# A first stage rearranged: context loaded already turned, the norm of x by pairs of tiles, the first convolution among the turns

**Trace summary.** How to read it: one execution, slowest core, us unless ns; L and a number is a source line. 1 busy time by engine, 2 the same in 40 slices (tenths; PEclk the granted TensorE clock), 3 DMA queues, 4 the chain that set the end, 5 groups by cost and what they waited for, 6 DMA issues and landing times.

```text
span 1143.3 us, 13422 instructions
## 1 busy us (share of the span) xinstructions
PE 1065.9 (93%) x4924; PEld 861.4 (75%) x4924; DVE 607.7 (53%) x1040; ACT 459.1 (40%) x849; POOL 608.9 (53%) x438
## 2 busy tenths in 40 slices
PE   5799998588889879899999999999999999999997
PEld 4677776455568768677678888888888888888886
DVE  5499999847875564548352352424424343342223
ACT  4454554441185535865433233223322332322231
POOL 1588996120032455211137777676775677667671
PEclk9899999789999989999999999999999999999999
DMA  8212211000011001003222222343314432232211
GB/s 303 100 56 64 56 56 28 1 1 1 1 38 38 1 6 61 1 0 143 112 84 101 69 81 92 93 155 116 113 69 141 154 114 74 99 106 88 91 48 37
DMA packets 24560, 85.49 MB, mean 75 GB/s; under 512 B 3168, under 2 KB 3824, under 8 KB 23728
## 3 DMA queue, kind: packets, MB, share of 16 engines
q1 hardware_dynamic: 22384, 80.45, 20.6%
q10 hardware_dynamic: 2112, 4.19, 1.0%
HBM read 74.85 MB, written 9.78 MB: 74 GB/s over the span
## 4 chain that ended last, share of the span: by engine, by line
PE 71%; DVE 20%; issue 4%; ACT 3%; POOL 1%; POOLq 0%; DVEq 0%; ACTq 0%
PE banks L330 22%; PE banks L331 21%; PE banks L332 21%; DVE qt L1450 6%; DVE pr L1444 6%; PE banks L325 2%; DVE pr L1446 1%; DVE stat L1469 1%; ACT xn L682 1%; DVE junk L1546 1%; ACT zt L834 1%; PE banks L1265 1%; PE banks L989 1%; PE banks L1043 1%; DVE xxl L1621 0%
## 5 line engine op out<-in xcount | busy, mean ns | idle before, releaser
L1851 DVE TENSOR_TENSOR hf<-banks,silu 128x512 f32<-128x512 f32 x132 | 91.3, 692 | 323.4 <-PE banks L332 322.2
L594 POOL TENSOR_TENSOR gul<-wst,guh 128x1280 fp32r<-128x1280 f32 x44 | 129.9, 2951 | 141.6 <-DVE guh L1734 135.7
L604 POOL TENSOR_TENSOR hl<-hf,hh 128x512 fp32r<-128x512 f32 x129 | 178.3, 1412 | 8.6 <-ACT hh L947 8.6
L989 PE MATMUL banks<-kv,strip 128*128 128x288 f32 x640 | 157.0, 409 | 4.1 <-POOL kv L495 4.1
L947 ACT ACTIVATE hh<-hf 128x512 fp32r<-128x512 f32 x132 | 83.6, 633 | 190.3 <-DVE hf L1851 190.3
L989 PEld LDWEIGHTS banks<-kv,strip 128*128 128x128 f32 x640 | 122.7, 192 | 38.3 <-issue 4.4
L945 ACT ACTIVATE silu<-banks 128x512 f32<-128x512 f32 x132 | 78.9, 598 | 167.0 <-PE banks L332 166.9
L330 PE MATMUL banks<-xf,guh 128*128 128x512 f32 x352 | 137.3, 390 | 0.8 <-POOL gul L594 0.8
L331 PE MATMUL banks<-xf,guh 128*128 128x512 f32 x352 | 137.1, 389 | 0.0
L332 PE MATMUL banks<-xf,gul 128*128 128x512 f32 x352 | 137.0, 389 | 0.0
L529 POOL TENSOR_TENSOR rstd<-vare,mhalf 128x2 f32<-128x2 f32 x32 | 25.8, 806 | 184.1 <-DVE vare L1478 184.1
(11 more groups left out here) (281 smaller groups left out, 2283.6 us busy)
## 6 DMA issues: line engine op xcount, KB each, us to landing
wst<-in_chunk_w SPq DMA_DIRECT2D x44, 960.0 KB, 4.7
strip<-toep SPq DMA_DIRECT2D x32, 256.0 KB, 3.1
xres<-in_x ACTq DMA_DIRECT2D x4, 1024.0 KB, 13.3
cin<-in_ctx SPq DMA_DIRECT2D x16, 256.0 KB, 5.1
xf_s<-xf SPq DMA_DIRECT2D x2, 2048.0 KB, 7.7
out<-xres SPq DMA_DIRECT2D x16, 256.0 KB, 2.1
xf<-xf_s SPq DMA_DIRECT2D x8, 512.0 KB, 5.7
mk<-hot_s SPq DMA_DIRECT2D x14, 256.0 KB
```

What stands on the lines that cost most here:

```text
L594: pool.tensor_tensor(gul[:, u, :], wst[:, u, 0:GU_W], f(guh[:, u, :]), ALU.subtract).then_inc(gul_ready, 1)
L604: pool.tensor_tensor(hl[:, u, s, :], hf[:, s, :], f(hh[:, u, s, :]), ALU.subtract)\
L989: mm = pe.matmul(dst, strip[:, h % 3, far:far + P], view(kv, h % 3, m * BATCH * PAIRS, [[PAIRS, BATCH], [1, PAIRS]]), start=m == 0, stop=m ...
L1851: dve.tensor_tensor(hf[:, s, :], banks[:, 7, :], silu[:, s % 2, :], ALU.mult).then_inc(mul_done, 1)
```

**Old kernel.**

| what | us |
|---|---|
| three runs, median (lowest to highest) | 1145.74 (1143.6 to 1146.3) |
| profiled execution | 1145.11 |
| its span, first to last instruction | 1143.3 |
| first statistics of x on VectorE | 8.17 |
| PE's first convolution starts | 39.97 |
| VectorE's first product of the convolution stage | 48.00 |
| PE turns the first tile behind the convolution stage | 203.14 |

**Reference program.**

```python
x = x + _L0_xattn_ref(ctx_2048, ctx_2048, _layernorm(x, axis=-1), L0_xattn_ssm_kernel, L0_xattn_D, 8)
...
def _L0_xattn_ref(k, v, q, ssm_kernel, D, head_dim):
    B, HD, L = k.shape                       # 8, 256, 512
    ...
    kv = jnp.einsum('bhil,bhjl->bijhl', k_, v_)
    # a causal convolution of kv with ssm_kernel along L, through an FFT
    out = y + kv * D[None, None, None, :, None]
    out = jnp.einsum('bijhl,bhil->bjhl', out, q_)
```

**Change tried.** The host hands over the context by feature: `ctx_in` is now 2 halves x 128 features x 32 pieces x 128 floats, where a half holds the rows of 16 heads. SyncE loads a half straight into `ct` in one transfer of 2 MB, whose 4096 pieces of 512 bytes go to every other 512 bytes of a partition. The first half stands where the first four tiles of the context stood; the second stands behind the three strips, and SyncE waits for it before it issues the small weights. `cin`, PE's 64 matmuls on it and ScalarE's 16 copies from banks 0 to 3 are gone.

The norm of x goes by pairs of tiles: statistics on VectorE, power and minus mean times power on GpSimd (`rstd`, `nmr`), and of each four tiles ScalarE scales three and VectorE one (tile 2 of the four). `kv_of(0)` stands on GpSimd behind the fifth pair's root, `doubled_k(0)` and `doubled_k(1)` on ScalarE behind its fourth and seventh pair. PE convolves head 0 in three pieces between the turns of pairs 4 to 7; head 1, whose banks the turns use, waits for `END_A`.

```diff
@@ SyncE
-            for g in range(GROUPS):
-                for j in range(GROUP):
...
-                    sp.dma_start(cin[:, j, :], cr[GROUP * g + j]).then_inc(c_in[j], 16)
...
+            def ctx_half(half):
+                sp.dma_start(ct[:, :].rearrange("p (m c) -> p m c", m=MB)[:, :, half * P:(half + 1) * P], ctx_in[half])\
+                    .then_inc(ct_in[half], 16)
+
+            ctx_half(0)
+            sp.wait_ge(kern_ready, 1)
+            sp.dma_start(bass.AP(toep, 0, [[P + DIM, HEADS], [1, P + DIM]]), kern[:, :]).then_inc(toep_written, 16)
             sp.wait_ge(toep_written, 16)
             for h in range(3):
                 sp.dma_start(strip[:, h, :], strip_of(h)).then_inc(strip_in[h], 16)
 
+            ctx_half(1)
+            sp.wait_ge(ct_in[1], 16)
@@ GpSimd
-            ln_rstd(pool, "A")
-            after(pool, END_A)
...
+            for n in range(TILES // 2):
+                s = slice(2 * (n % 2), 2 * (n % 2) + 2)
+                pool.wait_ge(lx_var, n + 1)
+                pool.tensor_tensor(rstd[:, s], vare[:, 0, s], mhalf[:, s], ALU.pow).then_inc(lx_pow, 1)
+                pool.wait_ge(lx_pow, n + 1)
+                pool.tensor_tensor(nmr[:, s], vare[:, 1, s], rstd[:, s], ALU.mult).then_inc(lx_rstd, 1)
+                if n == 4:
+                    kv_of(0)
...
-            for h in range(3):
-                kv_of(h)
+            kv_of(1)
+            kv_of(2)
@@ ScalarE
+            def apply_x(n):
+                act.wait_ge(lx_rstd, n + 1)
+                for t in (2 * n, 2 * n + 1):
+                    j = t % GROUP
+                    if j != 2:
+                        act.wait_ge(xa_turned, raised(xa_turned) + t + 1 - GROUP)
+                        act.activation(xn[:, j, :], xres[:, t, :], ACT.Identity,
+                                       bias=nmr[:, j:j + 1], scale=rstd[:, j:j + 1]).then_inc(xa_act, 1)
...
             def doubled_k(h):
+                if h == 0:
+                    act.wait_ge(ct_in[0], 16)
+                if h == HEADS // 2:
+                    act.wait_ge(ct_in[1], 16)
...
+            apply_x(0)
+            for n in range(1, TILES // 2):
+                apply_x(n)
+                keep_q(2 * n - 2)
+                keep_q(2 * n - 1)
+                if n == 3:
+                    doubled_k(0)
+                if n == 6:
+                    doubled_k(1)
+            keep_q(TILES - 2)
+            keep_q(TILES - 1)
+            after(act, END_A)
             doubled_q(0)
+            doubled_k(2)
@@ PE
+            for n in range(5):
+                turn_q(n)
+            conv(0, (0, 1))
+            turn_q(5)
+            conv(0, (2,))
+            turn_q(6)
+            conv(0, (3,))
+            turn_q(7)
+            for h in range(1, HEADS):
+                conv(h, (0, 1, 2, 3))
@@ VectorE
+            for n in range(TILES // 2):
...
+                if n >= 2:
+                    dve.wait_ge(xa_act, 2 * n - 2 - (n - 1) // 2)
+                for j in range(2):
+                    i = dve.bn_stats(stat6[:, s + j, :], xres[:, 2 * n + j, :])
...
+                if n >= 1:
+                    apply_x(n - 1)
```

More of the change, by code:

```diff
@@ L348, in heads @@
             weigh(RHEADS - 1)
-        END_A = [(ct_copied, TILES), (qt_copied, TILES), (xa_turned, TILES)]
+        END_A = [(ct_in[0], 16), (qt_copied, TILES), (xa_turned, TILES)]
         END_CONV = [(conv_out, HEADS)]
@@ L617, in _, with keep_q @@
                               xr[GROUP * g:GROUP * g + GROUP].rearrange("t p d -> p t d")).then_inc(x_in[g], 16)
[L618 to L627, removed]
+            def apply_x(n):
[6 more added lines that the diff above has]
+                                       bias=nmr[:, j:j + 1], scale=rstd[:, j:j + 1]).then_inc(xa_act, 1)
+            def keep_q(t):
+                act.wait_ge(xa_turned, raised(xa_turned) + t + 1)
+                act.activation(turned(qt, t), split(banks[:, 4 + t % GROUP, :]), ACT.Copy).then_inc(qt_copied, 1)
             def doubled(dst, src, h):
@@ L967, in _, with turn_q, conv @@
             pe.wait_ge(s_const, 16)
[L968 to L972, removed]
-                for j in range(GROUP):
-                    pe.wait_ge(ln["A"]["xn"], raised(ln["A"]["xn"]) + GROUP * g + j + 1)
-                    pe.wait_ge(qt_copied, raised(qt_copied) + GROUP * g + j + 1 - GROUP)
-                    turn(pe, 4 + j, split(xn[:, j, :]), xa_turned)
-            after(pe, END_A)
-            for h in range(HEADS):
-                u = h % 2
-                pe.wait_ge(strip_in[h % 3], 16 * (h // 3 + 1))
-                pe.wait_ge(kv_ready, h + 1)
-                if h >= 2:
-                    pe.wait_ge(y_free, h - 1)
-                for lb in range(KB):
+            def turn_q(n):
+                for t in (2 * n, 2 * n + 1):
+                    if t % GROUP == 2:
+                        pe.wait_ge(xa_vec, t // GROUP + 1)
+                    else:
+                        pe.wait_ge(xa_act, t + 1 - (t + 2) // GROUP)
+                    pe.wait_ge(qt_copied, raised(qt_copied) + t + 1 - GROUP)
+                    turn(pe, 4 + t % GROUP, split(xn[:, t % GROUP, :]), xa_turned)
+            def conv(h, rows):
+                u = h % 2
+                if rows[0] == 0:
+                    pe.wait_ge(strip_in[h % 3], 16 * (h // 3 + 1))
+                    pe.wait_ge(kv_ready, h + 1)
+                    if h == 1:
+                        after(pe, END_A)
+                    if h >= 2:
+                        pe.wait_ge(y_free, h - 1)
+                for lb in rows:
                     dst = banks[:, 4 * u + lb, :].rearrange("p (b c) -> p b c", b=BATCH)[:, :, 0:PAIRS]
```

48 lines of the change are left out of this document (25 added, 23 removed).

**Forecast.** DVE alone was taken to bound from 48.00 us, behind a ladder without overlap and full DMA engines. Half landed at 24.0, strip 27.6, PE done 38.4, DVE starting 41.8: gain 6.2 from 1145.1, so 1139 us, range 1132.5 to 1142.0.

**Outcome.** The edit saved 0.68% of the run time.

The changed kernel took 1138.53 us (median of four runs, 1136.16 to 1139.02) against 1145.23 of the kernel before, a ratio of 0.9932, with an interval of 0.9920 to 0.9945. Run again later on another chip, beside runs of before there, it took 1136.74 against 1147.07, 0.9910 (0.9893 to 0.9927). The profiled execution took 1136.16, with a span of 1134.4.

The account below looks back on a forecast made before the run.

Parts of the forecast that it names:

- What bounds the kernel: Convolution stage: DVE alone sets the pace from 48.00 us, 4.83 a head; ahead of it stands a ladder without overlap.
- What is removed: Context's 64 matmuls (11.1 us of PE) and 16 copies (8.7 of ACT): frees both engines and banks 0 to 3.
- The context's transfer: Loads at the start: first half lands last, at 24.0 us; ACT waits for it, PE for the strip until 27.6.
- My sign of being wrong: Start of the kernel: `ct` landed by 20 us with ACT busy throughout, which would mean a time of 1134.
- the case that x is last: Queues share by bytes: x's second megabyte lands near 18 us, `kv_of(0)` done by 28.0, the same place in the end.
- The price of a piece: Context load: each 512-byte piece costs a DMA engine 35 ns, with bounds of 22 and 89.
- The rival at full rate: Context load: pieces cost 22 ns, all landed at 20.7 us, gain 9.5, time 1135.6; chance 0.26.
- From there: Strip to DVE's first product, 14.2 us: head 0 6.68, six tiles' turns 4.1, then last copy, doublings, spread; product at 41.8.
- The pairs are worth nothing beside this sum: Norm of x: pairs and DVE scaling one in four add nothing, as the wait for the first half covers them.
- handed back at the fourth strip: Second half delays strip 3, margin 1.6 us; gain 2 to 5, time 1140 to 1143; chance 0.16 with a longer lower clock.
- Not slower: Rival on the context load: a piece costs 89 ns like a row, time 1152.7 us, deciding from 59 ns; chance 0.04.
- Head 1 behind `END_A`: Rival at head 1's start: head 0 early but DVE no earlier; needs 1.5 us more to cost anything; chance 0.04.

Follow-up runs that it names:

- the ninth run: The changed kernel run again without alteration, on another chip: 1136.74 us against 1147.07 for the kernel before.
- the fourth run, run 4: Kernel before with only the context loaded by feature in two halves, its turns and copies gone, norm and convolution order as before: 1148.75 us against 1145.08.
- the fifth, run 5: Changed kernel with head 0 convolved as one piece behind all eight pairs' turns: 1140.70 us, against 1146.00 for the kernel before.
- run 2: Changed kernel with each context half loaded by eight transfers of four 512-byte pieces a partition: 1136.68 us, against 1145.08 for the kernel before.
- run 6: Changed kernel with VectorE scaling all 16 tiles by pairs and ScalarE none: 1142.26 us, against 1146.00 for the kernel before.
- run 12: Changed kernel with each context half in eight transfers cut by partitions, 16 each: 1159.58 us, against 1145.48 for the kernel before.
- run 11: Changed kernel, context in 4 KB runs, first half behind x's second megabyte, last turn ahead of head 0's third piece: 1133.42 us against 1147.07 before.

**Why the prediction was right, and where its steps were not.**

The time, 1138.5 against 1139, and the sign came out. That the median came within half a microsecond is luck in part: the stage moved by 8.4 where I had 6.2, the profiled execution gained 9.0 and the median 6.7, and on the ninth run's chip the median gained 10.3. Two errors worked against each other on the way: PE began head 0 at 28.48, 0.9 later than forecast, and came from there to VectorE's product 2.9 sooner.

*What bounds the kernel.* "From 48.00 on it is DVE alone" was wrong. VectorE can go at 4.72; the 4.83 is PE's. It did no harm to the sum, since both were shifted by nearly the same.

*What is removed.* Right, and sharper than I put it: the fourth run shows the removed work worth nothing by itself, and its transfer a loss of 3.7 us. The worth of the removal is the banks and the room for head 0, some 2 us by the fifth.

*The context's transfer.* This is the step that failed. I had the half last, at 24.0, with ScalarE waiting for it and PE for the strip behind it. The half was in by 16.6, the strips were issued at 17.22, x's second megabyte came after the half, at 17.9, and VectorE waited; PE then started behind `kv`. My sign of being wrong, `ct` landed by 20, had come, but ScalarE was not busy throughout: it stood 6.26 us for the norm ahead of its row at 21.04. I named the case that x is last in one sentence, as a sharing by bytes, with `kv_of(0)` by 28.0; measured, `kv` ended near 28.2 and PE started at 28.48. So the sum held by the alternative that I thought the same in the end, and not by the path that it was worked out on.

That the half goes ahead because of its packets is shown by the counts. Wherever both queues are at work they get equal numbers of packets: 178 and 178 with 8 KB on SyncE's queue, 331 and 331 with 4 KB, 80 and 80 with 16 KB, all with one transfer a half; 1169 and 1166, and 818 and 818, with 512 bytes and eight transfers. So x's share of the bytes was set by the size of the other queue's packet (a fifth, a third, a ninth, four fifths), whatever the number of transfers, and the order of the landings turned with it. My condition for the half to be last, turns by piece, held where a piece was a packet: in run 2 it landed last, at 22.9. The Trainium skill's page DMA: Bandwidth & Descriptors (Queues, rings and completion order) says that an engine takes turns between queue rows by whole packets, typically of some 9 to 17 descriptors. The trace agrees on the turns, with 178 packets for each queue, and on the size for the half, if a piece is a descriptor, with 16 pieces a packet; x's packets of one row and run 2's of one piece are smaller.

*The price of a piece.* 35 ns was high by a fifth: 29 measured, and the lower bound of 22 was too low. The rival at full rate did not come true: pieces of 512 bytes moved at 291 GB/s where rows of 2 KB moved at 391. The Trainium skill's page DMA: Bandwidth & Descriptors (Specifications) puts the least transfer for line rate at 512 bytes; the measurement differs, and decides.

*From there.* 14.2 us forecast from PE's start to VectorE's product, 11.3 measured. The form was right: PE went without a gap from 28.48 to the end of its last turn at 36.46, and ScalarE waited 0.38 us for that turn. PE's terms were too large: head 0's pieces took 5.69 (1.96 + 1.62 + 2.11) and not 6.68, the six tiles' turns 3 x 1.04 and not 4.1, and they overlap, so that all took 8.0 us where 10.8 was forecast.

*"The pairs are worth nothing beside this sum"* was wrong. The transfers hold the norm up at its start, not at its end; the six pairs behind 17.9 are then on the path, and ScalarE's share of them is worth about 3 us (run 6). The new norm as a whole, with head 0's columns and products among it, is worth 10.5 us on top of the new context (run 5 beside run 4). It was put at nothing because the wait for the half was to cover it.

*The rivals.* Not handed back at the fourth strip: SyncE had issued the last weight by 34.9, and PE waited for no strip. The mechanism is real, though: in run 12, with the second half late, PE waits 9.23 us there. Not slower: a piece cost 29 ns, far from the 59 at which that case began. Head 1 behind `END_A` did count, by the 0.94 us for the last copy and what run 11 regains. In the chances, 0.50 + 0.26 and half of 0.16 make 0.84, not 0.85.

**What to carry to other kernels.**

When two queues load at once, ask what arrives first as well as when all is in: here a transfer in packets of 8 KB held back one in rows of 2 KB, which got a fifth of the bytes. Cut or delay the bulk that is wanted later, and look at the landing of each transfer, not only at the sum of bytes. And a part that removes hidden work can be a loss alone and a gain as room for another part, so measure parts both ways.

**What was not expected of the hardware.**

How a transfer was cut into packets: with 32 pieces of 512 bytes a partition on 128 partitions, 16 pieces went in a packet; as eight transfers, whether of 4 pieces on 128 partitions or of 32 pieces on 16, each piece was a packet (20624 against 28528 on the page); runs of 4 and 16 KB were a packet each. Transfers on 16 partitions moved at 113 GB/s with nothing beside them. And issuing eight such transfers held SyncE for 16.3 us (run 2) and 21.8 us (run 12, 2.11 to 23.90), where the change's one took 0.67; a reason was not tried.
